# Graph network layer one: 10 gathered tiles a step instead of 11, 103 counted chunks in 106 steps, two of 21 evictions on VectorE

**Trace summary.** How to read it: one execution, slowest core, us unless ns; L and a number is a source line. 1 busy time by engine, 2 the same in 40 slices (tenths; PEclk the granted TensorE clock), 3 DMA queues, 4 the chain that set the end, 5 groups by cost and what they waited for, 6 DMA issues and landing times.

```text
span 5904.1 us, 135401 instructions
## 1 busy us (share of the span) xinstructions
PE 4808.0 (81%) x38742; PEld 3058.2 (52%) x38742; DVE 4287.2 (73%) x10857; ACT 3407.0 (58%) x10769; POOL 4337.9 (73%) x4403
## 2 busy tenths in 40 slices
PE   0888888888858888888888888888888888888887
PEld 0676676677654444444444444444444444444444
DVE  4888888888836777777767777777777777777776
ACT  0788888888815555555555555555555555555554
POOL 1777777777747777777777777777777777777775
PEclk9999999999959999998989988998998999899998
DMA  3000000000011111111111111111111111111111
GB/s 69 12 13 13 13 13 13 13 13 13 13 20 19 18 19 19 18 19 19 18 19 19 19 19 19 19 18 19 19 18 19 19 18 19 19 19 18 19 19 24
DMA packets 525313, 109.97 MB, mean 19 GB/s; under 512 B 450464, under 2 KB 521369, under 8 KB 525150
## 3 DMA queue, kind: packets, MB, share of 16 engines
q0 software_dynamic: 140288, 71.94, 8.3%
q1 hardware_dynamic: 384348, 37.45, 5.1%
q10 hardware_dynamic: 642, 0.17, 0.0%
HBM read 104.35 MB, written 4.81 MB: 18 GB/s over the span
## 4 chain that ended last, share of the span: by engine, by line
POOL 50%; issue 21%; PE 14%; DMA 5%; ACT 3%; DVE 3%; POOLq 1%; DVEq 0%; SPq 0%; ACTq 0%
POOL rows L514 50%; PE ps L1263 6%; DMA rows<-h_dram,src_sb 4%; PE ps L1249 2%; ACT shared L631 1%; PE ps L1224 1%; DVE both L1034 1%; DMA src_sb<-in_src 1%; PE ps L1232 1%; ACT shared L629 1%; PE ps L1204 1%; PE ps L1244 1%; PE ps L1272 1%; PE ps L1279 1%; POOLq L141 0%
## 5 line engine op out<-in xcount | busy, mean ns | idle before, releaser
L514 POOL DMA_INDIRECT rows<-h_dram,src_sb x4372 | 4307.8, 985 | 1470.3 <-issue 1448.4
L1263 PE MATMUL ps<-both,onehot 128*56 128x256 f32 x6456 | 1756.6, 420 | 0.0
L1027 DVE TENSOR_TENSOR both<-ps,shared 128x768 f32<-128x768 f32 x807 | 771.7, 956 | 849.1 <-PE ps L1249 788.7
L581 ACT ACTIVATE both<-ps 125x600 bf16<-125x600 f32 x2079 | 1228.8, 695 | 239.0 <-PE ps L1153 235.7
L1263 PEld LDWEIGHTS ps<-both,onehot 128*56 128x56 f32 x6456 | 842.1, 141 | 737.1 <-issue 299.9
L627 ACT ACTIVATE shared<-rows 128x32 f32<-128x32 f32 x807 | 187.2, 232 | 1655.3 <-DMA rows<-h_dram,src_sb 1650.9
L631 ACT ACTIVATE shared<-rows,sh_sb 128x24 f32<-128x24 f32 x3228 | 1006.1, 312 | 0.0
L1153 PE MATMUL ps<-shared,act 128*128 128x300 bf16 x4158 | 877.6, 296 | 108.4 <-DVE shared L907 86.8
L629 ACT ACTIVATE shared<-rows,sh_sb 128x8 f32<-128x8 f32 x3228 | 921.1, 285 | 0.0
L1249 PE MATMUL ps<-w_sb,act 64*128 64x256 f32 x6456 | 831.9, 377 | 0.0
L907 DVE TENSOR_SCALAR shared<-both,code_now 128x600 bf16<-128x600 f16 x2079 | 822.5, 396 | 0.0
(11 more groups left out here) (157 smaller groups left out, 3567.0 us busy)
## 6 DMA issues: line engine op xcount, KB each, us to landing
rows<-h_dram,src_sb POOLq DMA_INDIRECT x4372, 2.4
rad_sb<-in_edge_attr SPq DMA_DIRECT2D x538, 24.0 KB
sh_sb<-in_edge_attr SPq DMA_DIRECT2D x269, 24.0 KB
src_sb<-in_src SPq DMA_DIRECT2D x269, 6.0 KB
dst_sb<-in_dst SPq DMA_DIRECT2D x269, 6.0 KB
h_dram<-h_sb SPq DMA_DIRECT2D x8, 390.6 KB
src_sb<-in_src SPq DMA_DIRECT2D x104, 5.5 KB
dst_sb<-in_dst SPq DMA_DIRECT2D x104, 5.5 KB
```

Source lines behind the costliest of these rows:

```text
L514: pool.indirect_dma_start(out=rows[:, slot, c, 0:F], out_offset=None, in_=h_dram[k], in_offset=bass.IndirectOffsetOnAxis(ap=src_sb[:, slot ...
L581: nc.scalar.activation(counts[0:LO, slot, 0:HI * TD].rearrange("p (b h e) -> p b h e", b=2, e=TD)[:, :, :, k * D:k * D + D], ps[0:LO, PS_C ...
L1027: nc.vector.tensor_tensor(prod[slot][:, ts, 4 * B:7 * B].rearrange("p t (g w u) -> p t g w u", g=3, w=MUL), weights_of(slot, g)[:, :, 0:3 ...
L1263: ins = nc.tensor.matmul(ps[0:W, PS_SUM, 0:4 * B], onehot[:, slot, c], features, start=(c == 0), stop=(c == C - 1))
```

**Old kernel.**

| | before |
|---|---|
| median of the timed runs | 5,911.37 us |
| profiled execution, its own time | 5,905.9 us |
| span of the profile | 5,904.1 us |
| loop stretch 1000 to 1400 us: TensorE busy | 345.80 us |
| VectorE busy | 327.80 us |
| ScalarE busy | 333.81 us |
| GpSimd busy | 309.78 us |
| granted TensorE clock there | 0.99 |
| sums of gathered rows run from | 183.3 to 1,703.3 us |

**Reference program.**

```python
h = jnp.maximum(_layernorm(x, axis=-1), 0.0)
msgs = h[src]
summed = jax.ops.segment_sum(msgs, dst, num_segments=n)
cnt = jax.ops.segment_sum(jnp.ones_like(dst, dtype=x.dtype), dst, num_segments=n)
neigh_mean = summed / jnp.maximum(cnt, 1.0)[:, None]
x = x + jax.nn.relu(jnp.concatenate([h, neigh_mean], axis=1) @ W + b)
```

**Modification.** A step gathers 10 tiles and a counted part of 103 chunks takes the rest, so that the loop has 106 steps, 103 of them with a chunk. The counts of tiles 6 and 14 of each chunk are evicted by VectorE, right behind its one-hots of tiles 9 and 17, and the others by ScalarE; the waits of TensorE are split over two semaphores to match. The last step counts 44 edges twice, which are masked by two memsets instead of one. The table `lo_tab` gets a buffer of its own.

```diff
-ND = 99
-C0 = 11
+ND = 103
+C0 = 10
...
+TWICE0 = E0 + I0 * CHUNK0 - E
+MASKED0 = [(TWICE0 // C0, TWICE0 % C0, C0)] + [(TWICE0 // C0 + 1, 0, TWICE0 % C0)] * (TWICE0 % C0 > 0)
...
+BY_DVE = (6, 14)
+DVE_UPTO = [sum(t <= k for t in BY_DVE) for k in range(T)]
+ACT_UPTO = [k + 1 - DVE_UPTO[k] for k in range(T)]
+N_DVE, N_ACT = len(BY_DVE), T - len(BY_DVE)
...
-        lo_tab = h_flat[:, TILES:TILES + (TILES + 1) // 2].bitcast(f16)
+        lo_tab = sb("lo_tab", [P, TILES], f16)
...
+        def counts_of(slot, k):
+            return counts[0:LO, slot, 0:HI * TD].rearrange("p (b h e) -> p b h e", b=2, e=TD)[:, :, :, k * D:k * D + D]
+
+        def counted_in(k):
+            return ps[0:LO, PS_COUNT[k % RING]:PS_COUNT[k % RING] + 2, 0:KEYS // 2].rearrange("p b (h d) -> p b h d", d=D)
...
                     for k in range(T):
-                        evacuate(m, slot, k)
+                        if k not in BY_DVE:
+                            evacuate(m, slot, k)
...
+            def evacuate(m, slot, k):
+                dve.wait_ge(counted, m * T + k + 1 + RING)
+                dve.wait_ge(dense, m + 1)
+                nc.vector.tensor_copy(counts_of(slot, k), counted_in(k)).then_inc(dve_evacuated, 1)
...
                     if full:
                         hot_of(m, slot, k)
+                        if k - RING in BY_DVE:
+                            evacuate(m, slot, k - RING)
...
             def count(m, k):
                 pe.wait_ge(hot, m * T + k + 1)
-                pe.wait_ge(evacuated, m * T + k + 1)
+                before, round_ = (k - RING, 1) if k >= RING else (T - RING + k, 0)
+                if before in BY_DVE:
+                    pe.wait_ge(dve_evacuated, (m + round_) * N_DVE + DVE_UPTO[before])
+                else:
+                    pe.wait_ge(evacuated, (m + round_) * N_ACT + ACT_UPTO[before])
...
                 if k == 1:
-                    pe.wait_ge(evacuated, c * T + T + RING)
+                    pe.wait_ge(evacuated, c * N_ACT + 2 * N_ACT)
+                    pe.wait_ge(dve_evacuated, c * N_DVE + 2 * N_DVE)
```

More of the change, by code:

```diff
@@ L32 @@
 I0 = -(-(E - E0) // CHUNK0)
-MASKED0 = (E0 + I0 * CHUNK0 - E) // C0
-assert E0 + I0 * CHUNK0 - E == MASKED0 * C0 and I0 >= ND + 2 and I0 <= P
+TWICE0 = E0 + I0 * CHUNK0 - E
+MASKED0 = [(TWICE0 // C0, TWICE0 % C0, C0)] + [(TWICE0 // C0 + 1, 0, TWICE0 % C0)] * (TWICE0 % C0 > 0)
+assert I0 >= ND + 2 and I0 <= P
 RING = 3
+BY_DVE = (6, 14)
+DVE_UPTO = [sum(t <= k for t in BY_DVE) for k in range(T)]
+ACT_UPTO = [k + 1 - DVE_UPTO[k] for k in range(T)]
+N_DVE, N_ACT = len(BY_DVE), T - len(BY_DVE)
+assert max(BY_DVE) + RING < T
 assert T % RING == 0
@@ L330, in gnn @@
         coded, split, rest, h3_ready = sem("coded"), sem("split"), sem("rest"), sem("h3_ready")
-        picked, hot, counted, evacuated = sem("picked"), sem("hot"), sem("counted"), sem("evacuated")
+        picked, hot, counted = sem("picked"), sem("hot"), sem("counted")
+        evacuated, dve_evacuated = sem("evacuated"), sem("dve_evacuated")
         dense, dense_out, spotted, placed, dense_added = (sem(t) for t in ("dense", "dense_out", "spotted", "placed", "dense_added"))
@@ L560, in _ @@
             nc.scalar.activation(h3[0:NP, :, F:2 * F], h_sb[0:NP], ACT.Copy).then_inc(split, 1)
-            act.sem_inc(evacuated, RING)
+            act.sem_inc(evacuated, N_ACT)
             act.sem_inc(act2_done, 1)
@@ L580, in evacuate @@
                 act.wait_ge(counted, m * T + k + 1 + RING)
[L581 to L584, removed]
+                nc.scalar.activation(counts_of(slot, k), counted_in(k), ACT.Copy).then_inc(evacuated, 1)
             def dense_step(r, n, s, slot, use, then):
@@ L663, in _ @@
             dve.sem_inc(dense_out, 1)
+            dve.sem_inc(dve_evacuated, N_DVE)
             dve.sem_inc(L1.added, 1)
@@ L843, in one_hot @@
                 dve.wait_ge(L.based, n + 1)
+                for upto, first, after in masked:
+                    nc.vector.memset(local[0:upto, first:after], -1.0).then_inc(L.masked, 1)
                 if masked:
-                    nc.vector.memset(local[0:masked, 0:tiles], -1.0).then_inc(L.masked, 1)
-                    dve.wait_ge(L.masked, r + 1)
+                    dve.wait_ge(L.masked, (r + 1) * len(masked))
                 nc.vector.tensor_tensor(out, columns, local[:, 0:tiles].unsqueeze(2).broadcast_to([P, tiles, W]),
@@ L948, in dense_step @@
                         dve.wait_ge(L0.scattered, n + 2)
-                        one_hot(L0, r, n, s, onehot0, dst_sb[:, slot, 0:C0], MASKED0 if last else 0)
+                        one_hot(L0, r, n, s, onehot0, dst_sb[:, slot, 0:C0], MASKED0 if last else [])
                 if last:
@@ L1007, in products @@
                 dve.wait_ge(L1.scattered, n * NG + NG)
-                one_hot(L1, r, n, s, onehot[:, slot], dst_sb[:, slot], MASKED if is_last(s) else 0)
+                one_hot(L1, r, n, s, onehot[:, slot], dst_sb[:, slot], [(MASKED, 0, C)] if is_last(s) else [])
                 def vectors_by_sh1(g):
```

**Forecast.** GpSimd's gathers bound the loop before, VectorE's work plus waiting after: 103 steps of 14.7 us and three of 13.5 us make 1,555 against 1,540 us, +14 us, so 5,925 us, range 5,840 to 5,960 us.

**Outcome.** Slower: a run takes 1.2% more time than it did.

The changed kernel takes 5,991.76 us (median of 3 runs, 5,980.39 to 5,992.38) against 5,911.37 us: a ratio of 1.0125, 95% interval 1.0102 to 1.0149. It is 1.25% slower, and outside the forecast range of 5,840 to 5,960 us. The profiled execution took 5,980.39 us, with a span of 5,978.6 us against 5,904.1 us.

What follows compares the result with a forecast made beforehand.

Steps and rivals of the forecast that it cites:

- Slack behind GpSimd: Loop of layer one: without GpSimd's 1.0 us wait for rows, TensorE and VectorE would need about 13.8 of 14.8 us.
- the forecast's sum: Layer one's loop: 103 full steps of 14.7 us and three gather-only steps of 13.5 us, 1,555 against 1,540 us, +14 us.
- VectorE's waiting: Each full step: 1.3 us waiting for the previous chunk's last product, added to 13.6 us of VectorE's work.
- The credit of 0.2 us: Each full step: about 0.2 us taken off because VectorE is ahead, giving 14.7 us.
- The rival named: Evictions fall into VectorE's 1.3 us wait, ScalarE's relief helps TensorE: step 13.9 us, kernel 5,843 us; faster by over 0.2%: 0.36.
- ScalarE: rightly left out: Each step: ScalarE goes from 12.4 us busy to about 11.2 us, but is not what is waited for most.

**Why the prediction was wrong.**

**The main cause.** The kernel became 1.25% slower because VectorE does the evictions of tiles 6 and 14 in the middle of a step, where TensorE follows it closely. TensorE's count three tiles on needs the PSUM banks that such an eviction frees, and VectorE evicts only behind that tile's one-hots. TensorE waited for each of the 206 evictions, 102.2 us in all ahead of its weight loads, which is 1.0 us a step. With the same split of the work and these two evictions given back to ScalarE, a counted step took 14.20 us instead of 15.38 us, and the kernel 5,862.5 us, 0.5% less than the kernel before beside it; 103 steps of 1.18 us are 121 us, and the spans of the two profiles differ by 5,978.6 - 5,858.4 = 120.2 us. (By the ratios to the kernel before, each taken beside it, the two evictions cost 1.8%, an estimate of 104 us.) With the old split and the two evictions alone the kernel took 5,973.6 us, beside 5,895.5 us without them. The cost goes by the eviction: with one of the two on VectorE a step took 14.74 us and the kernel 5,910.0 us. No run tells the direct wait for the eviction from the delay of the one-hots behind it, and none has the eviction earlier, ahead of that tile's one-hots.

**Direction and mechanism: right.** The forecast was slower, 5,925 us (with a chance of 0.43 for slower and 0.36 for faster, so hardly a firm one), on the ground that the loop, bound by GpSimd's gathers before, would become bound by VectorE and TensorE. The chain of waits shows it: GpSimd's gathers and issue were 92% of it before; after, the leading lines are VectorE's one-hots and TensorE's counts and products.

**Slack behind GpSimd: oversized.** This term stood behind the way to a gain and not in the forecast's sum. The forecast took TensorE's wait for gathered rows, 1.0 us of the step of 14.8 us, as time that falls away, leaving 13.8 us. Without the evictions on VectorE the step came down only to 14.20 us. A wait that ends with a gather hides other waits that run beside it. VectorE waits at the same place (it adds the gathered sums): 20.4 us of that wait ended with TensorE before, and where it had gone, 11.6 us in 26 steps remained for "issue", 0.45 us a step; in the code an address load and three waits for semaphores stand there, ahead of the addition. That fits the missing 0.4 us in size; no run takes the address load away.

**The step that failed: VectorE's waiting.** The forecast added 13.6 us of VectorE's work to 1.3 us of waiting, took off 0.2 us for VectorE being ahead, and came to 14.7 us a step; it took 15.38 us. Measured after the change: 342.42 / 26 = 13.2 us of work, 0.4 us less than estimated, though one eviction of 600 values took 769 ns against the estimate of 780 ns. The one-hots took less: the long ones averaged 377 ns instead of 397 ns. The waiting was 57.6 / 26 = 2.2 us: the 1.3 us for the last product, which was right, and 0.9 us that the forecast left out: 0.3 us for TensorE's product ahead of adding the counted sums and 0.2 us at the one-hots, both as long in the profile of before (8.1 and 4.9 us in 27 steps), and the 0.45 us of issue that had been hidden. The credit of 0.2 us did not come: the wait for the last product stayed at 1.3 us. 13.2 + 2.2 = 15.4 us. The kernel with all evictions on ScalarE shows the same 2.2 us of waiting, (400 - 337.33) / 28.1, beside 12.0 us of work. With 15.38 us in place of 14.7 us the forecast's own sum gives about +85 us for the loop; measured were +84.7 us: the counted steps took 126.4 us more, and the steps behind them that only gather 41.7 us less. This term alone put the measured time outside the range.

**The rival named: false here, true elsewhere.** The forecast's strongest way to a gain was that the evictions fall into the wait of 1.3 us. At tiles 6 and 14 they do not: a delay there reaches TensorE within a tile, TensorE ends its step later by as much, and the wait for its last product stays at 1.3 us. Placed at tiles 16 and 17, just ahead of that wait, the same two evictions left a step of 14.21 us and a kernel of 5,855.4 us, and the wait went to 0.0. VectorE did the same work in both (13.2 and 13.3 us a step).

**ScalarE: rightly left out.** With all 21 evictions it is busy 12.6 us of 14.20 us, and at each of the 98 counts that TensorE waited for in 400 us VectorE's one-hot came last, not the eviction. Taking two evictions off ScalarE without harm to TensorE, with VectorE doing them at the end of its one-hots, left the step at 14.21 us. So the change relieved an engine that was not waited for.

**Left out: the stages outside the loop.** The first count starts at 156.1 us instead of 172.9 us, which nothing in the forecast spoke of. Without it the kernel would be slower by another 17 us, so that the forecast's total came closer by luck than its loop did (+14 us forecast, +84.7 us measured). Layer two took 6.2 us more; its code is unchanged, and with 4,074.4 to 4,100.4 us in the six profiles that is its usual scatter.

The Trainium skill, "VectorE: DVE Perf Modes", section "Why PSUM operands drop a tier", says that an operand in PSUM keeps VectorE from its faster two-port modes, and holds an f32 one at the slowest. The trace agrees as far as it goes: 600 f32 values out of PSUM took VectorE 769 ns, the 600 values of a one-hot made from f16 in SBUF 377 ns. The two differ in type as well as in source, and no run here parts them.

**What to carry to other kernels.**

Work moved to a less busy engine is free only if it stands where that engine waits, and the wait must not move with it: here VectorE was idle 2.2 us a step, and the same two evictions cost 1.18 us a step in the middle and 0.01 us just ahead of its longest wait. When the bounding engine is relieved, add up the next chain with all of its waits and issue gaps, the small ones too, before crediting the difference, since the waits that the bound engine causes hide others. And try the parts of a change alone: the new split gave 0.5%, part of it by the earlier start, and the evictions that came with it cost 1.8% (1.0125 / 0.9949).

**What the hardware showed beside it.**

- The start of the kernel moved by 17 us. In the timeline SyncE's issue of the fifth load of destinations, its sixth load in all, took 22.12 us before, and the ninth 17.82 us:

```profile
7.04 22.12 SPq L389 DMA_DIRECT2D both<-in_dst  x1
...
30.91 17.82 SPq L395 DMA_DIRECT2D both<-in_dst  x1
```

  After, with 10 tiles to a gathered chunk, the sixth took 1.76 us, and only the ninth was slow, with 19.40 us:

```profile
6.80 1.76 SPq L402 DMA_DIRECT2D both<-in_dst  x1
...
10.86 19.40 SPq L408 DMA_DIRECT2D both<-in_dst  x1
```

  So one of two stalls is gone. VectorE's first work on the destinations started at 48.20 us before, when their load ended a wait of 21.01 us, and at 30.50 us after, with no wait:

```profile
48.20 3.35 DVE L703 TENSOR_REDUCE low<-both 128x2 f32<-128x3072 int32 x1 [21.01 <-DMA both<-in_dst]
```

```profile
30.50 3.35 DVE L715 TENSOR_REDUCE low<-both 128x2 f32<-128x3072 int32 x1
```

  It repeats with the sizes: the first count started at 172.1 us in the other kernel with 99 chunks and 11 tiles, and at 154.4 to 155.3 us in the three others with 103 and 10. What in the sizes brings the stall was not tried.

- A gather lasts longer beside VectorE's work. In the step shown, one beside VectorE's one-hots lasted 1.13 us, and one in VectorE's wait (idle for 1.12 us before 1217.12 us) 0.94 us:

```profile
1212.06 1.13 POOL L527 DMA_INDIRECT rows<-h_dram,src_sb  x1 [0.30 <-issue]
...
1216.16 0.94 POOL L527 DMA_INDIRECT rows<-h_dram,src_sb  x1 [0.30 <-issue]
```

  Worked out from the trace over the whole 400 us after, the 57 gathers during which VectorE was busy less than three quarters of the time averaged 0.94 us, and the 179 during which it was busy for 95% or more 1.00 us. Why the long one-hots averaged 377 ns after the change and 397 ns before stays open. It is not the number of gathers in a step: they averaged 379 ns with 11 gathers and the two evictions, and 386 ns with 10 gathers and one. The Trainium skill, "GPSIMD Engine Reference", section "Specifications", has the two engines share their SBUF interfaces, with contention when VectorE is in a mode of two ports or reads two inputs from SBUF. The gathers' lengths fit that, but no run here shows in which mode VectorE was.
